# Two mixtures of experts: norm, transposes, logits and lists in one block, with the weight loads issued inside it

## What was changed

Norm and router become one function with one block, `front`. SyncE issues the constants, six of the eight `up`, then the 16 stores of normalised rows as they become ready, then the last two `up`, its bias and `down`. TensorE works out the logits of tile t-2 behind the transposes of tile t. In the first mixture normalised rows and transposes have SBUF of their own, so all of `down` is loaded in the front; in the second they still lie in the last four `down`, which are loaded, with the bias of `down` in both mixtures, from the experts' block. The experts wait for `up` at the first block and for `down` at the third.

```diff
-def route(nc, name, layer, xnT, lists, constants, constants_loaded, refill):
+def front(nc, name, layer, xres, xn, xnT, ident, lists, constants, constants_loaded, xn_rows, rows_stored, load_constants, load_weights):
...
         @block.sync
         def _(sp):
-            refill(sp, logits_done, inverse_done)
+            load_constants(sp)
+            load_weights(sp, 0)
+            for t in range(TILES):
+                sp.wait_ge(dst_done, t + 1)
+                sp.dma_start(xn_rows[t * P:(t + 1) * P, :], xn[:, t, :]).then_inc(rows_stored, 16)
+            load_weights(sp, 1)
+            sp.wait_ge(rows_stored, 16 * TILES)
+        @block.gpsimd
+        def _(pool):
+            nc.gpsimd.memset(exponent[:, :], -0.5).then_inc(exponent_set, 1)
+            pool.wait_ge(exponent_set, 1)
+            for g in range(TILES // LN_GROUP):
+                pool.wait_ge(variance_done, g + 1)
+                cols = slice(g * LN_GROUP, (g + 1) * LN_GROUP)
+                nc.gpsimd.tensor_tensor(rstd[:, cols], variance[:, cols], exponent[:, cols], ALU.pow).then_inc(rstd_done, 1)
 
         @block.tensor
         def _(pe):
-            pe.wait_ge(*constants_loaded)
-            for t in range(TILES):
+            def logits_of(t):
+                pe.wait_ge(copied, t + 1)
                 for c in range(EC):
                     ins = nc.tensor.matmul(pl[:, t, :], xnT[:, c, t * P:(t + 1) * P], Wr[:, c, :],
                                            start=c == 0, stop=c == EC - 1)
-            ins.then_inc(logits_done, 1)
+                return ins
+            for t in range(TILES):
+                pe.wait_ge(dst_done, t + 1)
+                if t >= 4:
+                    pe.wait_ge(copied, t - 3)
+                for c in range(EC):
+                    ins = nc.tensor.transpose(turned[t % 4][:, c, :], xn[:, t, c * P:(c + 1) * P], ident[:, :])
+                ins.then_inc(turned_done, 1)
+                if t == 2:
+                    pe.wait_ge(*constants_loaded)
+                if t >= 2:
+                    logits_of(t - 2)
+            logits_of(TILES - 2)
+            logits_of(TILES - 1).then_inc(logits_done, 1)
             pe.wait_ge(masks_done, 1)
...
         def _(act):
+            for t in range(TILES):
+                act.wait_ge(turned_done, t + 1)
+                nc.scalar.activation(xnT[:, :, t * P:(t + 1) * P], turned[t % 4][:, :, :], ACT.Copy).then_inc(copied, 1)
             act.wait_ge(shifted, 2)
...
         @block.vector
         def _(dve):
...
+            moments_of(0)
+            for g in range(TILES // LN_GROUP):
+                if (g + 1) * LN_GROUP < TILES:
+                    moments_of(g + 1)
+                dve.wait_ge(rstd_done, g + 1)
+                for t in range(g * LN_GROUP, (g + 1) * LN_GROUP):
+                    nc.vector.tensor_scalar(xn[:, t, :], xres[:, t, :], moments[:, t, 0:1], rstd[:, t:t + 1],
+                                            ALU.subtract, ALU.mult).then_inc(dst_done, 1)
             s = Steps(dve, step)
...
-def experts(nc, name, layer, ident, lists, xn_rows, y_rows, up, down, bup, bdown, weights_ready, ff):
+def experts(nc, name, layer, ident, lists, xn_rows, y_rows, up, down, bup, bdown, up_ready, down_ready, load_rest, ff):
...
+        @block.sync
+        def _(sp):
+            load_rest(sp)
...
                 if isinstance(s, int) and s == 0:
                     turn_x(0, 0)
-                    pe.wait_ge(weights_ready[0], weights_ready[1])
+                    pe.wait_ge(*up_ready)
+                if isinstance(s, int) and s == 2:
+                    pe.wait_ge(*down_ready)
...
         def _(dve):
             v = nc.vector
-            dve.wait_ge(weights_ready[0], weights_ready[1])
+            dve.wait_ge(*up_ready)
 
             def body(s, r):
                 q = r % 2
+                if isinstance(s, int) and s == 2:
+                    dve.wait_ge(*down_ready)
...
-            constants_loaded, weights_loaded, rows_stored = sem("constants_loaded"), sem("weights_loaded"), sem("rows_stored")
+            constants_loaded, rows_stored = sem("constants_loaded"), sem("rows_stored")
+            up_loaded, down_loaded = sem("up_loaded"), sem("down_loaded")
...
-            lent = TILES // FC
-            xn = down[:, NE - lent:, :, :].rearrange("p e f n -> p (e f) n")
-            xnT = down[:, NE - 2 * lent:NE - lent, :, :].rearrange("p e f n -> p (e f n)").rearrange("p (c t) -> p c t", c=EC)
+            if layer == 0:
+                lent = 0
+                xn, xnT = sb3("xn", [P, TILES, E]), sb3("xnT", [P, EC, TOKENS])
+            else:
+                lent = 2 * TILES // FC
+                xn = down[:, NE - lent // 2:, :, :].rearrange("p e f n -> p (e f) n")
+                xnT = down[:, NE - lent:NE - lent // 2, :, :].rearrange("p e f n -> p (e f n)").rearrange("p (c t) -> p c t", c=EC)
 
             lists["row1h"] = bdown[:, :, :].rearrange("p e n -> p (e n)").bitcast(BF16).rearrange("p (s r) -> p s r", r=P)
-            def load_down(sp, experts_):
-                for e in experts_:
-                    sp.dma_start(down[:, e], I[wdown][e].rearrange("(c p) n -> p c n", p=P)).then_inc(weights_loaded, 16)
-            def refill(sp, logits_done, inverse_done):
-                sp.wait_ge(rows_stored, 16 * TILES)
-                load_down(sp, range(NE - lent, NE))
-                sp.wait_ge(logits_done, 1)
-                load_down(sp, range(NE - 2 * lent, NE - lent))
-                sp.wait_ge(inverse_done, 1)
-                sp.dma_start(bdown[:, :, :].rearrange("p e n -> p (e n)"),
-                             I[wbdown].to_broadcast([P, NE * E])).then_inc(weights_loaded, 16)
 
             constants = [(Wr[:, :, :], I[f"L{layer}_router"].rearrange("(c p) n -> p c n", p=P)),
                          (iota[:, :], I["iota"].to_broadcast([P, P])), (lane[:, :], I["lane"]), (before[:, :], I["before"])]
             if layer == 0:
                 constants.append((br[:, :], I["L0_ffn_router_bias"].to_broadcast([P, NE])))
-            with nc.Block() as block:
-                @block.sync
-                def _(sp):
-                    for dst, src in constants:
-                        sp.dma_start(dst, src).then_inc(constants_loaded, 16)
-                    for e in range(NE):
-                        sp.dma_start(up[:, e], I[wup][e].rearrange("(c p) n -> p c n", p=P)).then_inc(weights_loaded, 16)
+            def load_constants(sp):
+                for dst, src in constants:
+                    sp.dma_start(dst, src).then_inc(constants_loaded, 16)
+            def load_down(sp, experts_):
+                for e in experts_:
+                    sp.dma_start(down[:, e], I[wdown][e].rearrange("(c p) n -> p c n", p=P)).then_inc(down_loaded, 16)
+            def load_weights(sp, stage):
+                for e in range(NE - 2) if stage == 0 else range(NE - 2, NE):
+                    sp.dma_start(up[:, e], I[wup][e].rearrange("(c p) n -> p c n", p=P)).then_inc(up_loaded, 16)
+                if stage == 1:
                     sp.dma_start(bup[:, :, :].rearrange("p e n -> p (e n)"),
-                                 I[wbup].to_broadcast([P, NE * E * 4])).then_inc(weights_loaded, 16)
-                    load_down(sp, range(NE - 2 * lent))
-            layer_norm(nc, f"{name}ln", xres, xn, ident, xnT, store=(xn_rows, rows_stored))
-            route(nc, f"{name}r", layer, xnT, lists, (Wr, br, iota, lane, before), (constants_loaded, 16 * len(constants)), refill)
+                                 I[wbup].to_broadcast([P, NE * E * 4])).then_inc(up_loaded, 16)
+                    load_down(sp, range(NE - lent))
+            def load_rest(sp):
+                sp.dma_start(bdown[:, :, :].rearrange("p e n -> p (e n)"),
+                             I[wbdown].to_broadcast([P, NE * E])).then_inc(down_loaded, 16)
+                load_down(sp, range(NE - lent, NE))
+            front(nc, f"{name}r", layer, xres, xn, xnT, ident, lists, (Wr, br, iota, lane, before),
+                  (constants_loaded, 16 * len(constants)), xn_rows, rows_stored, load_constants, load_weights)
             c3.close()
             experts(nc, f"{name}e", layer, ident, lists, xn_rows, y_rows, up, down, bup, bdown,
-                    (weights_loaded, 16 * (2 * NE + 2)), ff)
+                    (up_loaded, 16 * (NE + 1)), (down_loaded, 16 * (NE + 1)), load_rest, ff)
         combine(nc, f"{name}c", gates, y_rows, xres, out)
```

More of the change, by code:

```diff
@@ L648, in route @@
         Wr, br, iota, lane, before = constants
+        stats = sb("stats", [P, TILES, 6])
+        moments = sb("moments", [P, TILES, 2])
+        variance = sb("variance", [P, TILES])
+        exponent = sb("exponent", [P, TILES])
+        rstd = sb("rstd", [P, TILES])
+        turned = [ctx.enter_context(nc.psum_tensor(f"{name}_turned{i}", [P, EC, P], F32)) for i in range(4)]
+        stats_done, moments_done, variance_done = sem("stats_done"), sem("moments_done"), sem("variance_done")
```

(14 more changed lines are left out.)

## What the kernel has to compute

```python
def _L0_ffn_ref(hidden_states, ...):
    logits = flat @ router_weight.T + router_bias
    scores = jax.nn.softmax(logits, axis=-1)
    topk_w, topk_idx = jax.lax.top_k(scores, TOP_K)        # 2 of 8 experts
    gu = jnp.einsum('th,ehn->ten', flat, gate_up_proj) + gate_up_bias   # 256 -> 1024
    ...
    down = jnp.einsum('tei,eih->teh', act, down_proj) + down_bias       # 512 -> 256
    ...
def _L1_ffn_ref(x, Wg, W1, b1, W2, b2):
    ...                                                    # 2 of 8 experts, capacity C
    h = jax.nn.gelu(jnp.einsum('ecd,edf->ecf', xe, W1) + b1[:, None, :], approximate=False)
    ye = jnp.einsum('ecf,efd->ecd', h, W2) + b2[:, None, :]             # 1024 -> 256
    ...
x = x + _L0_xattn_ref(_layernorm(x, axis=-1), ...)
x = x + _L0_ffn_ref(_layernorm(x, axis=-1), ...)
x = x + _L1_xattn_ref(ctx_1024, _layernorm(x, axis=-1), ...)
x = x + _L1_ffn_ref(_layernorm(x, axis=-1), ...)
```

## The kernel as it stood

| | before |
|---|---|
| median of 3 runs | 2371.99 us |
| profiled execution, its own time | 2374.06 us |
| its span | 2372.3 us |
| PE busy | 1998.0 us (84%) |
| DVE busy | 1255.8 us (53%) |
| ACT busy | 908.9 us (38%) |
| POOL busy | 621.2 us (26%) |
| mean DMA rate | 71 GB/s |

### Profiler output for the unedited kernel

One profiled execution on the slowest core, in us unless ns is written; L12 is line 12 of the kernel. 1 busy time (PEld: TensorE's weight loads), 2 busy tenths in 40 slices (PEclk: granted clock), 3 DMA queues, 4 the chain that ended last, 5 costly groups with the idle time before them and its releaser, 6 DMA issues. The chain is left out here.

```text
span 2372.3 us, 37776 instructions
## 1 busy us (share of the span) xinstructions
PE 1998.0 (84%) x12252; PEld 1542.5 (65%) x12253; DVE 1255.8 (53%) x3015; ACT 908.9 (38%) x1746; POOL 621.2 (26%) x570
## 2 busy tenths in 40 slices
PE   5788648999048999999999999999999824999993
PEld 3568535666037887787788888778787613676762
DVE  4371145666435667666677666766667615112223
ACT  3543212222024555454555555555555401222320
POOL 2200002332145324332343332433224001222220
PEclk9999858999557999999999999999999965999997
DMA  4412261111303122112221112211222064101113
GB/s 180 158 42 99 110 229 53 46 46 40 101 17 78 46 64 64 37 44 49 63 56 45 46 46 64 64 44 39 47 63 57 1 254 158 32 32 33 33 31 117
DMA packets 93669, 167.59 MB, mean 71 GB/s; under 512 B 22129, under 2 KB 54575, under 8 KB 91451
## 3 DMA queue, kind: packets, MB, share of 16 engines
q1 hardware_dynamic: 82875, 142.65, 20.8%
q0 software_dynamic: 8320, 20.65, 3.0%
q10 hardware_dynamic: 2304, 2.10, 0.3%
HBM read 79.90 MB, written 32.41 MB: 47 GB/s over the span
## 5 line engine op out<-in xcount | busy, mean ns | idle before, releaser
L1661 DVE TENSOR_REDUCE a_part_peak<-a_slot 128x1 f32<-128x512 f32 (+1 forms) x512 | 354.6, 731 | 316.2 <-PE a_slot L1486 315.7
L1623 ACT ACTIVATE a_probT<-a_slot 128x640 f32<-128x640 f32 x256 | 180.4, 705 | 483.1 <-PE a_slot L1495 261.7
L1486 PE MATMUL a_slot<-a_KHL,a_QHL 128*128 128x512 f32 (+1 forms) x1536 | 343.7, 359 | 20.9 <-DVE a_probT L1684 10.2
L1486 PEld LDWEIGHTS a_slot<-a_KHL,a_QHL 128*128 128x128 f32 x1536 | 271.8, 190 | 120.1 <-issue 52.7
L1611 ACT ACTIVATE a_prob<-a_slot,a_npeak 128x1024 f32<-128x1024 f32 x256 | 284.2, 1110 | 3.9 <-DVE a_npeak L1663 3.9
L1511 PE MATMUL a_po<-a_probT,a_V 128*64 128x256 f32 (+1 forms) x2304 | 277.0, 385 | 0.0
L1495 PE MATMUL a_slot<-ident,a_prob 128*128 128x128 f32 x2048 | 268.9, 275 | 0.0
L1495 PEld LDWEIGHTS a_slot<-ident,a_prob 128*128 128x128 f32 x2048 | 237.8, 144 | 8.5 <-issue 0.2
L1438 PE MATMUL a_side<-a_W,a_latT 128*128 128x128 f32 x1536 | 205.0, 286 | 22.3 <-DVE a_KT L1671 10.4
L1511 PEld LDWEIGHTS a_po<-a_probT,a_V 128*64 128x64 f32 (+1 forms) x2304 | 153.6, 136 | 87.3 <-issue 21.8
L1438 PEld LDWEIGHTS a_side<-a_W,a_latT 128*128 128x128 f32 x1536 | 191.4, 200 | 28.3 <-DVE a_KT L1671 14.9
(11 more groups left out here) (320 smaller groups left out, 3028.1 us busy)
## 6 DMA issues: line engine op xcount, KB each, us to landing
a_KHL<-a_KT SPq DMA_DIRECT2D x128, 256.0 KB, 4.3
a_QHL<-a_QT SPq DMA_DIRECT2D x128, 128.0 KB, 2.3
m_up<-_L_ffn_gate_up_proj_dram SPq DMA_DIRECT2D x8, 1024.0 KB
m_up<-in_L_ffn_W_dram SPq DMA_DIRECT2D x8, 1024.0 KB
m_down<-in_L_ffn_W_dram SPq DMA_DIRECT2D x8, 1024.0 KB
a_prob_dram<-a0p_zeros SPq DMA_DIRECT2D x4, 1632.0 KB, 10.6
a_dist_dram<-a_dist SPq DMA_DIRECT2D x4, 1632.0 KB, 8.2
a_band_prob<-a_prob_dram SPq DMA_DIRECT2D x4, 1632.0 KB, 6.8
```

The costliest lines, as they stand in the source:

```text
L1486: ins = t_.matmul(out[:, lo:hi], q, KHL[:, pair.parity, h, part, lo:hi], start=part == 0, stop=part == 1)
L1623: a_.activation(probT[:, u // 4 % 2, HALF:KT_TILES, h, u % 2 * P:(u % 2 + 1) * P], slot[u % 2][:, HALF * P:KT_TILES * P].rearrange("p (t q ...
L1661: v.tensor_reduce(part[:, i:i + 1], slot[u % 2][:, lo:hi], AX.X, ALU.max).then_inc(part_peaked, 1)
```

## Timing with the edit

Change in run time: -2.7%.

The changed kernel takes 2308.20 us (median of four runs, 2304.88 to 2312.56) against 2372.26 us for the kernel before (four runs, 2366.87 to 2379.66). The ratio is 0.9729, with a 95% interval of 0.9697 to 0.9761: faster by 2.7%, or 64 us. The profiled execution took 2306.83 us with a span of 2305.0 us, 67.3 us less than the span of before.

The account below looks back on a forecast made before the run. A barrier at the start of each mixture, until SyncE has issued the loads, was taken to bound the kernel. Gains of 55.5 + 14.4 + 4 = 74 us, less charges of 2 and 4, left 68: 2304 us, range 2290 to 2325.

Parts of the forecast that it names:

- The norm starts at once: Start of each mixture: VectorE's barrier waits of 15.9 and 39.6 us go, giving back 55.5 us.
- The barrier behind the norm, and the logits worked out between the transposes: Both mixtures: barrier waits of 12.1 and 2.3 us go; logits between transposes save about 2 us more in each.
- The making of the lists stays as it is: Front of both mixtures: the lists stay as they are, with no gain or charge.
- The load has just room enough beside the front: Front: issuing some 19 MB needs 45 to 50 us beside about 53 of norm, logits and lists; 2 us charged.
- Slower gathers and the wait at the third expert block: Second mixture: 5.3 MB loaded beside the first gathers, 13 to 17 us, awaited at third expert block; 4 us charged.
- The strongest way to a slower kernel: Both fronts: one queue loads at 162 GB/s, 19 MB take 117 us, kernel about 2430 us; slower given 0.02.

## Review

### Why the prediction was right, and which of its steps were off

The forecast was 2304 us, between 2290 and 2325; measured were 2308.2 us. The main cause of the 64 us is the one that it put first: each mixture's norm had to wait behind a barrier until SyncE had issued the weight loads, though it needs none of them. With these loads put back ahead of the norm, and all else left as changed, the kernel took 2354.1 us against 2308.2, and the waits at the norm's start were 15.5 and 39.5 us again. The second cause is that norm and logits share one block: with them in two blocks, and the loads still beside the norm, the kernel took 2333.4 us. The two losses, 46 and 25 us, add up to more than the 64 us gained: each part is worth more beside the other than alone.

- **The norm starts at once: 55.5 us forecast, 52.6 measured.** The waits went from 15.9 to 1.65 us and from 39.6 to 1.25 us. The rest, 2.9 us, is the time to leave one block and enter the next, which was left out of the sum.
- **The barrier behind the norm, and the logits worked out between the transposes: 14.4 + 4 = 18.4 us forecast, 21.0 measured.** From the norm's start to the logits' reading it takes 24.6 instead of 39.9 us in the first mixture and 23.4 instead of 29.0 in the second. PE works 19.2 of the first 24 us, as the sum of transposes and logits would have it, at half clock (granted 0.51 and 0.52, before 0.50 and 0.58 in stretches of norm and logits). That is 1.2 and 1.4 us a mixture more than forecast, which no run takes apart. The forecast took this barrier at its length before, 12.1 and 2.3 us. With norm and router in two blocks and the loads inside them, PE waited 9.9 and 10.8 us there: the fusion is worth 25 us once loads and stores share a queue, more in the second mixture than its old 2.3 us would tell.
- **The making of the lists stays as it is:** 28.3 and 29.6 us against 28.2 and 29.3.
- **The load has just room enough beside the front: 45 to 50 us of issuing forecast, 2 us charged.** SyncE was busy with it 47.8 us in the first mixture and 45.3 in the second, and was through 3.4 and 6.0 us before VectorE. No time was lost at the front's end. The forecast's own rates gave less room than it said: 19 MB at 357 GB/s take 53 us and not 50, as long as the 53 us that it gave norm, logits and lists (they took 51.2). And it looked at the issuing alone: after SyncE's last issue the load went on for 7 us in the second mixture, to 1942 us, and in the first mixture it was still moving when the first gather was issued at 328.7 us.
- **Slower gathers and the wait at the third expert block: 4 us forecast for the second mixture, 5.6 us measured in both.** The step was right in kind and a little small in size, and it was put in the wrong place. The wait for `down` cost nothing: its last four pieces and its bias, forecast to need 13 to 17 us, had moved 18 us after the first was issued, at 1960.3 us, and the third block began at 1963.8. The gathers cost all of it, and in both mixtures: from the first gather's issue to the first transposition 5.0 instead of 2.9 us in the first, where the bias of `down` is issued 0.8 us ahead of the gather and not 3.2 us ahead as before, and 6.5 instead of 2.9 us in the second. Over the kernels of this case this time grows with what else moves, though no run changed that load alone. It was 2.9 us in the kernel before, where the bias had all but landed when the first gather started; 4.35 and 4.5 us with the bias alone beside it (the first mixture with the loads put back ahead of the norm, and with two blocks); 5.0 and 5.6 us with the end of `down` as well (the first mixture of the changed kernel, and with the wait for `down` at the first block); and 6.5 to 6.8 us with four more `down`. The Trainium skill's page "DMA: Bandwidth & Descriptors" (section "Queues, rings and completion order") says that each DMA engine takes turns between its queues at packet granularity, so a gather on GpSimd's queue shares the engines with SyncE's loads. No row shows the turns themselves; the trace agrees with the sharing, with 336 GB/s moved while the first rows of the second mixture are gathered.
- **The wait for `down`, which stood ahead of the first expert block and stands at the third now,** was no term of its own. With TensorE's wait at the first block again the kernel took 2320.8 us, 12.6 more, and PE waited 11.7 us for `down` in the second mixture. Without this part the change would have given a fifth less.
- **The strongest way to a slower kernel** was a load at 162 GB/s, which would have made both fronts longer; it didn't come. While norm, logits and most of the lists ran, the load went at 320 to 400 GB/s in both. The 162 GB/s of before came from a stretch in which SyncE had nothing to issue for most of the time: it waited 0.6 us for the stores and 11.3 us for the logits before it issued the last two `down`.

The sum of the terms measured, 52.6 + 21.0 - 0.4 (lists) - 5.6 = 67.6 us, meets the 67.3 us by which the profiled span fell. The medians differ by 64.1 us; the 3 us between lie within the spread of the runs (13 us before, 8 us after).

### What to carry to other kernels

A block whose only work is to issue loads isn't free, and a barrier makes every engine pay for it: here its issuing took 13.8 us in the first mixture, for constants and 12.6 MB, and 38 us in the second, for constants and 16.8 MB, of which the last four transfers, behind the others in the queue, took 26.2 us. Put the issues beside work that doesn't need the data, in the order in which the data is needed, and put each wait at its first use. The Trainium skill's page "DMA: Bandwidth & Descriptors" (section "Rules for kernel authors") says the same, to issue a DMA early and to wait for it late; the trace agrees, with a wait of 11.7 us that appears when one wait is put two expert blocks too early. When loads go beside small stores in one queue, look for barriers behind the stores too. In the second mixture PE's wait at such a barrier grew from 2.3 to 10.8 us, and merging the two blocks took it off the path. Issuing the stores ahead of the weights, or on another queue, was not tried.

### What the runs showed of the hardware

- The time that SyncE needs to issue a transfer depends on what the queue still holds and on the transfer. Four `down` of 1 MiB took 8.7 us to issue into a queue that had just run empty (108 GB/s moved from 1942 to 1943 us), and 20.8 and 26.2 us behind other loads. Eight `up`, of 1 MiB too but with rows of 4 KB where `down` has 1 KB, took 7.2 us ahead of those 26.2. In the second mixture the 16 row stores took 17.3 us behind six `up`; in the kernel before they took 11.3 us, in which SyncE waited for the norm for 10.1 us.
- VectorE's statistics are as fast beside loads as without them: in the second mixture four tiles took 1.41 us at 1890.1 us, with 0 GB/s moved beside them, and 1.40 us at 1898.0 us beside 418 GB/s.
- TensorE's clock was at the full level (granted 1.00) to 1891 us, PE then having stood idle since 1888.4, and at half (0.50) from there to 1955 us, though PE was busy 19.2 of the front's first 24 us. It rose only in the first expert block: that block's eight matmuls took 6.2 us, those of the second, at 1.00, 3.7 us.
